# Attention scores from the projections themselves, by plain 4-byte products over 32 rows, two heads at a time

### What does this kernel compute?

```python
xn = layernorm(x)
q, k, v = heads(xn @ Wq), heads(ctx @ Wk), heads(ctx @ Wv)
scores = einsum('bhqd,bhkd->bhqk', q, k) / sqrt(16)
scores = scores - (1 - mask) * 1e9 - (1 - tril) * 1e9
x = x + tanh(g_x) * merge(softmax(scores) @ v)
xn2 = layernorm(x)
logits = xn2 @ Wg
# the top 2 of 8 experts, weighted by the softmax of the two logits
x = x + tanh(g_f) * sum_e weight_e * ((silu(xn2 @ W1[e]) * (xn2 @ W2[e])) @ W3[e])
```

### What does the change do?

The queries and keys are no longer split and restacked. The keys are copied once from PSUM, in 4 bytes. The queries are copied twice, each time with a scale per row: one copy has the second 16 rows of each 32 at zero, the other the first 16. A head's score product is then plain 4-byte over 32 rows, which hold the head and a neighbour whose query rows are zero. The columns of the projection weights are arranged so that heads n and n + 1 (n even) lie in different groups of 32 rows. The scores of both are issued at step n, in turn into the two banks, once the masks of the two heads before are done. The split passes and all restacking DMAs go; the first round's expert load waits for two weight loads instead of for the restacking.

```diff
-            q_stack = [asb(f"q_stack{i}", [P, HEADS // 2, S], fp32r) for i in range(2)]
-            k_stack = [asb(f"k_stack{i}", [P, HEADS // 2, S], fp32r) for i in range(2)]
+            q_sub = [asb(f"q_sub{i}", [P, 2, KC, S]) for i in range(2)]
+            k_all = [asb(f"k_all{i}", [P, KC, S]) for i in range(2)]
...
-        def stack(engine, parities, dst, parts, copies, part, done):
-            for parity in parities:
-                for r in copies:
-                    rows = slice(64 * parity + DEPTH * r, 64 * parity + DEPTH * (r + 1))
-                    engine.dma_start(dst[rows, :, :].bitcast(fp32).rearrange("p i s -> p (i s)"),
-                                     parts[part][64 * parity:64 * (parity + 1), :, :].bitcast(fp32)
-                                     .rearrange("p k s -> p (k s)")).then_inc(done, 16)
 
...
-                if nxt:
-                    parities = range(2) if now else range(1)
-                    passed(k_upper, b + 2)
-                    stack(sp, parities, k_stack[1 - par], k_parts, (0, 2), 0, k_stacked)
-                    passed(k_out, b + 2)
-                    stack(sp, parities, k_stack[1 - par], k_parts, (1, 3), 1, k_stacked)
...
-                if nxt:
-                    passed(q_upper, b + 2)
-                    stack(sp, parities, q_stack[1 - par], q_parts, (0, 1), 0, q_stacked)
-                    passed(q_out, b + 2)
-                    stack(sp, range(2), q_stack[1 - par], q_parts, (2, 3), 1, q_stacked)
...
-            def upper_queries(q):
+            def even_queries(q, par):
+                act.wait_ge(q_scale_made, 4)
                 act.wait_ge(q_full, q + 1)
-                act.activation(q_parts[0][:, :, :], halves(ps_XQ), ACT.Copy, scale=SCALE).then_inc(q_upper, 1)
-            def upper_keys(q):
+                act.activation(q_sub[par][:, 0, :, :], halves(ps_XQ), ACT.Copy, scale=q_scale[:, 0:1]).then_inc(q_even_out, 1)
+            def copy_keys(q, par):
                 act.wait_ge(k_full, q + 1)
-                act.activation(k_parts[0][:, :, :], halves(ps_CK), ACT.Copy).then_inc(k_upper, 1)
+                act.activation(k_all[par][:, :, :], halves(ps_CK), ACT.Copy).then_inc(k_out, 1)
 
...
+            def query_scales():
+                dve.tensor_scalar(row_i[:, 1:2], row_i[:, 0:1], DEPTH, None, ALU.bitwise_and).then_inc(q_scale_made, 1)
+                dve.wait_ge(q_scale_made, 1)
+                dve.tensor_copy(row_odd[:, :], row_i[:, 1:2]).then_inc(q_scale_made, 1)
+                dve.wait_ge(q_scale_made, 2)
+                dve.tensor_scalar(q_scale[:, 0:1], row_odd[:, :], -SCALE / DEPTH, SCALE, ALU.mult, ALU.add).then_inc(q_scale_made, 1)
+                dve.tensor_scalar(q_scale[:, 1:2], row_odd[:, :], SCALE / DEPTH, None, ALU.mult).then_inc(q_scale_made, 1)
             def arrange(arranged, raw, loaded):
                 dve.wait_ge(loaded, 16)
                 for k in range(KC):
                     for dc in range(KC):
-                        src = raw[:, k, dc * P:(dc + 1) * P].rearrange("p (j c d) -> p c d j", c=2, j=4)
-                        dst = arranged[:, k, dc * P:(dc + 1) * P].rearrange("p (c d j) -> p c d j", c=2, j=4)
+                        src = raw[:, k, dc * P:(dc + 1) * P].rearrange("p (s j d) -> p j s d", s=2, j=4)
+                        dst = arranged[:, k, dc * P:(dc + 1) * P].rearrange("p (j s d) -> p j s d", s=2, j=4)
                         dve.tensor_copy(dst, src).then_inc(aranged, 1)
 
...
-            def lower_keys(q):
-                dve.wait_ge(k_upper, q + 1)
-                dve.tensor_tensor(k_parts[1][:, :, :], halves(ps_CK), k_parts[0][:, :, :], ALU.subtract).then_inc(k_out, 1)
-            def lower_queries(q):
-                dve.wait_ge(q_upper, q + 1)
+            def odd_queries(q, par):
+                dve.wait_ge(q_even_out, q + 1)
                 dve.sem_inc(passed_dve, 1)
-                dve.scalar_tensor_tensor(out=q_parts[1][:, :, :], in0=halves(ps_XQ), scalar=SCALE,
-                                         in1=q_parts[0][:, :, :], op0=ALU.mult, op1=ALU.subtract).then_inc(q_out, 1)
+                dve.tensor_scalar(q_sub[par][:, 1, :, :], halves(ps_XQ), q_scale[:, 1:2], None, ALU.mult).then_inc(q_odd_out, 1)
 
...
-            def scores(b, par, n):
+            def score_pair(b, par, n):
                 if n == 0:
-                    pe.wait_ge(q_stacked, STACK * b + STACK - Q_POOL)
-                    pe.wait_ge(k_stacked, STACK * b + STACK - K_POOL)
-                    pe.wait_ge(q_stacked_pool, Q_POOL)
-                    pe.wait_ge(k_stacked_pool, K_POOL)
-                pe.wait_ge(masked, HEADS * b + n + 1)
-                rows64, i = slice(64 * (n % 2), 64 * (n % 2) + 64), n // 2 % 4 * KC + n // 8
+                    pe.wait_ge(q_even_out, b + 1)
+                    pe.wait_ge(q_odd_out, b + 1)
+                    pe.wait_ge(k_out, b + 1)
+                pe.wait_ge(masked, HEADS * b + n + 2)
+                c, sub = n // 8, n // 4 % 2
                 for t in range(QT):
-                    ins = pe.matmul(ps_S[n % 2][:, t * S:(t + 1) * S], q_stack[par][rows64, i, t * P:(t + 1) * P],
-                                    k_stack[par][rows64, i, :], start=True, stop=True)
-                ins.then_inc(s_full, 1)
+                    for h in range(2):
+                        rows32 = slice(32 * (n % 4 + h), 32 * (n % 4 + h) + 32)
+                        ins = pe.matmul(ps_S[h][:, t * S:(t + 1) * S], q_sub[par][rows32, sub, c, t * P:(t + 1) * P],
+                                        k_all[par][rows32, c, :], start=True, stop=True)
+                        if t == QT - 1:
+                            ins.then_inc(s_full, 1)
 
...
-                    if now:
-                        scores(b, par, n)
+                    if now and n % 2 == 0:
+                        score_pair(b, par, n)
```

More of the change, by code:

```diff
@@ L81, in flamingo_moe @@
         neg_half = sb("neg_half", [P, QT])
+        row_i = sb("row_i", [P, 2], i32)
+        row_odd = sb("row_odd", [P, 1])
+        q_scale = sb("q_scale", [P, 2])
         count_i = sb("count_i", [P, P], i32)
@@ L115, in flamingo_moe @@
             cT = asb("cT", [P, KC, S])
-            q_parts = [asb(f"q_parts{i}", [P, KC, S], fp32r) for i in range(2)]
-            k_parts = [asb(f"k_parts{i}", [P, KC, S], fp32r) for i in range(2)]
             key_pen = asb("key_pen", [P, S])
@@ L211, in flamingo_moe @@
         c_full, c_out = sem("c_full"), sem("c_out")
[L212 to L215, removed]
+        q_full, q_even_out, q_odd_out = sem("q_full"), sem("q_even_out"), sem("q_odd_out")
+        k_full, k_out = sem("k_full"), sem("k_out")
+        q_scale_made = sem("q_scale_made")
         v_full, v_out = sem("v_full"), sem("v_out")
@@ L246, in flamingo_moe @@
         FREE_ROWS, FREE_X, FREE_UV, FREE_H, FREE_Y, FREE_YB = RB, 1, 2, 1, 2, 1
-        CONSTS_ATTN, CONSTS = 5, 17
+        CONSTS_ATTN, CONSTS = 6, 18
         LOOPED = TILES // RB * RB - RB
@@ L254, in flamingo_moe @@
         LOAD_C, LOAD_X = 1, 13
-        STACK = 16 * 2 * 4
-        Q_POOL, K_POOL = 16 * 2, 16 * 4
         LAG = 3
@@ L351, in one_round @@
                     if not now:
-                        sp.wait_ge(q_stacked, STACK - Q_POOL)
+                        passed(loaded_wv, 16 * 2)
                     load_expert(b + 1)
@@ L375, in _ @@
             const(pool.memset(neg_half[:, :], -0.5))
+            const(pool.iota(row_i[:, 0:1], pattern=[[0, 1]], base=0, channel_multiplier=1))
             const(pool.memset(causal[:, :, :], 0.0))
@@ L391, in one_round @@
                                        key_pen[:, :].unsqueeze(1).to_broadcast([P, QT, S]), ALU.add).then_inc(penalty_made, 1)
[L392 to L399, removed]
                 if prev and (now or nxt):
@@ L562, in one_round @@
                         if n == KEYS[1]:
-                            upper_keys(b + 1)
+                            copy_keys(b + 1, 1 - par)
                         if n == NORMS:
@@ L566, in one_round @@
                         if n == QUERIES[1]:
-                            upper_queries(b + 1)
+                            even_queries(b + 1, 1 - par)
                         if n == VALUES_COPY:
@@ L774, in one_round @@
                                 arrange(wq_sb, wq_raw, loaded_wq)
-                        if n == KEYS[1] + 1:
-                            lower_keys(b + 1)
                         if n == QUERIES[1] + 1:
-                            lower_queries(b + 1)
+                            odd_queries(b + 1, 1 - par)
                     if prev:
@@ L802, in one_round @@
                         top_two(slice(0, TT - QT))
+            query_scales()
             one_round(-1, 1, prev=False, now=False)
@@ L1033, in norms2_in @@
                 if nxt:
-                    pe.wait_ge(q_out, q + 3)
+                    pe.wait_ge(q_even_out, q + 3)
+                    pe.wait_ge(q_odd_out, q + 3)
                 elif q > B - 2:
```

### Where does the old version spend its time?

One profiled execution on the slowest core, in us unless ns is written; L12 is line 12 of the kernel. 1 busy time (PEld: TensorE's weight loads), 2 busy tenths in 40 slices (PEclk: granted clock), 3 DMA queues, 4 the chain that ended last, 5 costly groups with the idle time before them and its releaser, 6 DMA issues. The chain is left out here.

```text
span 543.2 us, 10046 instructions
## 1 busy us (share of the span) xinstructions
PE 506.5 (93%) x2722; PEld 342.1 (63%) x2723; DVE 285.0 (52%) x934; ACT 236.6 (44%) x522; POOL 175.5 (32%) x237
## 2 busy tenths in 40 slices
PE   7599999999999999999969999999999999999980
PEld 5476777777677777766757556556656655655560
DVE  4076777878787878797690323322322332332230
ACT  2067777777877787885100222222222222222220
POOL 5320111111111202010183055455445545545422
PEclk9779999999999999999986999999999999999996
DMA  6979797979799897900101023223222222322311
GB/s 165 154 190 151 165 139 211 130 214 129 208 134 224 118 220 97 214 20 21 40 0 30 19 40 48 48 39 47 49 39 41 46 48 39 48 48 39 47 23 19
DMA packets 37415, 50.24 MB, mean 93 GB/s; under 512 B 4944, under 2 KB 24016, under 8 KB 37392
## 3 DMA queue, kind: packets, MB, share of 16 engines
q1 hardware_dynamic: 24752, 34.23, 33.2%
q0 software_dynamic: 7824, 11.15, 12.9%
q10 hardware_dynamic: 4816, 4.59, 2.9%
HBM read 23.73 MB, written 9.44 MB: 61 GB/s over the span
## 5 line engine op out<-in xcount | busy, mean ns | idle before, releaser
L1136 PE MATMUL bank<-w_sb,rowsT 128*128 x312 | 147.3, 595 | 0.8 <-ACT rowsT L613 0.7
L535 ACT ACTIVATE probs<-probs,neg_max 128x256 f32<-128x256 f32 x256 | 114.9, 504 | 3.1 <-DVE neg_max L696 2.2
L696 DVE CUSTOM_DVE_ANT_0 probs<-bank,penalty 128x256 f32<-128x256 f32 x256 | 97.5, 419 | 30.7 <-PE bank L990 24.5
L893 DVE TENSOR_TENSOR hid<-bank,sig 128x512 f32<-128x512 f32 x39 | 27.0, 692 | 150.7 <-ACT sig L605 150.7
L462 POOL DMA_INDIRECT out_rows<-y,scatter_col x39 | 62.2, 1594 | 72.8 <-DVE y L900 68.4
L613 ACT ACTIVATE rowsT<-bank 128x256 f32<-128x256 f32 x39 | 15.0, 384 | 159.6 <-PE bank L1126 159.6
L1136 PEld LDWEIGHTS bank<-w_sb,rowsT 128*128 128x128 f32 x312 | 55.5, 190 | 43.2 <-issue 41.7
L1002 PE MATMUL bank<-ident,probs 128*128 128x128 f32 x512 | 80.1, 280 | 0.0
L1152 PE MATMUL bank<-w_sb,hidT 128*128 x312 | 73.7, 380 | 0.9 <-ACT hidT L609 0.9
L990 PE MATMUL bank<-k_stack,q_stack 64*128 64x256 f32 x256 | 64.7, 336 | 7.9 <-DMA q_stack<-q_parts 7.9
L1002 PEld LDWEIGHTS bank<-ident,probs 128*128 128x128 f32 x512 | 59.4, 143 | 19.9 <-issue 13.2
(11 more groups left out here) (137 smaller groups left out, 532.0 us busy)
## 6 DMA issues: line engine op xcount, KB each, us to landing
w_sb<-in_L_ffn_W SPq DMA_DIRECT2D x24, 512.0 KB, 7.0
q_stack<-q_parts SPq DMA_DIRECT2D x62, 128.0 KB, 5.0
k_stack<-k_parts SPq DMA_DIRECT2D x60, 128.0 KB, 5.3
out_rows<-x_res SPq DMA_DIRECT2D x8, 256.0 KB, 3.9
xn_rows<-xn_b SPq DMA_DIRECT2D x8, 256.0 KB, 5.4
c_in<-in_ctx ACTq DMA_DIRECT2D x7, 256.0 KB, 3.0
x_in<-in_x ACTq DMA_DIRECT2D x7, 256.0 KB, 6.7
mask_in<-in_mask_BxS_ik ACTq DMA_DIRECT2D x7, 128.0 KB, 6.9
```

The source lines that it names most:

```text
L535: ins = act.activation(probs[:, n % NSM, t, :], probs[:, n % NSM, t, :], ACT.Exp, bias=neg_max[:, n % NSM, t:t + 1], scale=-1.0)
L696: ins = dve.tensor_tensor_reduce(out=probs[:, n % NSM, t, :], in0=ps_S[n % 2][:, t * S:(t + 1) * S], in1=penalty[b_par][:, t, :], scale=1. ...
L1136: ins = pe.matmul(dst[par][:, :], rowsT[:, par, k * P:(k + 1) * P], w[:, bass.ds(e * (KC * H) + k * H, H)], start=k == 0, stop=k == KC - 1)
```

### What were the times without the change?

| | |
|---|---|
| median of 3 runs | 547.92 us (544.53 to 548.3) |
| profiled execution, span | 543.2 us |
| TensorE busy | 506.5 us (93%) |
| VectorE, ScalarE, GpSimd busy | 285.0, 236.6, 175.5 us |
| score products (L990) | 64.7 us busy, 256 records |
| packets of the queue q1, most of them the restacking's | 33.2% of 16 engines' span |

### What was predicted before the run?

It took TensorE, which never idles once attention has started, to bound the kernel. 548 us plus 9 (products) minus 9 (start) plus 1 (stalls) gave near 549, lowered to 547 for possible full overlap; range 534 to 590.

### Did it help?

Run time went up by 1.0%.

| | before | after |
|---|---|---|
| median of 11 runs | 546.39 us | 550.65 us |
| ratio after to before, 95% interval | | 1.0102 (1.0075 to 1.0128) |
| span of the profiled execution | 543.2 us | 548.5 us |
| TensorE busy | 506.5 us | 509.6 us |
| VectorE busy | 285.0 us | 283.7 us |

The account below looks back on a forecast made before the run.

Parts of the forecast that it names:

- 9 us more for the score products: Attention: a pair of heads' score products takes 1.0 us instead of 0.86, adding 0.14 us to each of 64 pairs.
- 9 us less at the start: Before the first scores: the 6.7 us wait for restacked queries goes; estimated 9 us saved, part of it by the clock.
- 1 us of stalls: Attention pairs: each pair now waits for both masks, which mostly fits beside TensorE's other work; 1 us added.
- 2 us off for the chance that two heads overlap fully: Score products: full overlap (minus 6 us) held about as likely as 1.0 us a pair, so near 549 became 547.
- about 1.9 us of VectorE after the scores, against 2.1 to 3.1 us of TensorE's other work per pair: Each attention pair: VectorE's wait for both masks mostly fits beside TensorE's other work, leaving 1 us in all.
- 6 us less in all if the overlap were full: Score products: if two heads overlap fully, a pair costs about 0.9 us instead of the assumed 1.0.
- The rival of 608 us: Score products: two heads don't overlap, 1.08 us more for each of 64 pairs, about 608 us; no separate chance given.
- The transfers: Attention rounds: the later restacking and its DMAs were already hidden, so no saving was counted for their removal there.

### Why was the prediction wrong?

It said 547 us, about no change: 9 us more for the score products, 9 us less at the start, 1 us of stalls, and 2 us off for the chance that two heads overlap fully. The kernel took 550.65 us against 546.39 (ratio 1.0102, interval 1.0075 to 1.0128), which is inside its range and on the other side.

**The main cause.** Scores issued two heads at a time wait for both masks of the pair before. This ties TensorE and VectorE into a cycle: scores of a pair, mask, what VectorE has between the masks, second mask, next scores. Over seven rounds of the attention TensorE idled 9.45 us where it had idled 1.60, and 8.1 us of that is the wait for the masks. Its busy time grew by 5.55 us. The start gave 7.1 us back and the end 1.0. By this sum, an estimate from the two profiles, the products alone would have left the kernel 2.5 us faster; with the 7.85 us of idle time it is 5.3 us slower.

A run with four more probability buffers and VectorE's side work between the masks cut short, TensorE's products left as they were, separates the two in the five rounds that hold a full round's work. Such a round took 28.81 us before, 30.37 after and 29.50 with the cut, and TensorE idled 0, 0.67 and 0 us in it. So the cycle costs 0.87 us a round, and the products cost 0.69. The kernel with the cut took 543.85 us, ratio 0.9931 (0.9909 to 0.9954). That it is below 1 is in part due to other work that the cut shortens: behind the attention it took 284.5 us, and the kernel before 287.6.

**The step that failed** is "about 1.9 us of VectorE after the scores, against 2.1 to 3.1 us of TensorE's other work per pair", from which it took that the masks mostly fit and put 1 us for stalls. It measured 7.85 us in the seven rounds, and round 0 waits too (1.11 us before its second pair). What it left out:

- Work between the masks. The 1.9 us counts only the two masks (four passes of 0.42 us). Between them VectorE gates the outputs (two reciprocals and two products, from 120.23 to 121.51 in the trace) or normalises the rows for the router (0.74 us).
- The buffers. The mask of the second head waits for transposes that TensorE makes only behind the pair's scores. With four more buffers this wait of VectorE fell from 8.8 to 0.9 us, TensorE's for the masks from 8.1 to 6.4, and a full round from 30.37 to 30.13 us.
- The last sequence. With no next sequence TensorE has less other work per pair, and the waits grow from at most 0.32 us each to as much as 1.32. The last two of the seven stretches hold 4.5 of the 7.85 us.

It named both chains' lengths as averages, where each pair has to fit by itself.

Pairing brings the waits with any products. The old kernel with its old products, only issued in pairs, waited 16.0 us for the masks in the seven rounds, where it had not waited for them. There a pair took 0.44 us in place of 0.86 and TensorE's busy time fell by 18.9 us, yet the rounds grew by 3.6 us. The masks are not all of that: 6.4 us were waits for restacked queries, and the mean granted clock was 0.96 in place of 1.00. In its two full rounds at a clock of 1.00 TensorE had 3.8 us less to do, and the round took 28.17 and 28.38 us in place of 28.81.

**The products** were sized nearly right, by the wrong parts. Forecast was 0.14 us more per pair, from a part overlap, and 6 us less in all if the overlap were full. The overlap is full, and nothing came of it, because its price was wrong: a pair takes 1.06 us where 0.9 was forecast for full overlap. One head issued alone also takes 1.06 us, and a kernel with all heads alone took 643.74 us, part of it by a lower granted clock. The 0.20 us more per pair (1.06 against 0.86) makes 12.8 us for 64 pairs. About 0.10 us a pair came back, since half as many changes between score products and others are left; that was not foreseen. The net is 0.10 a pair, 6 us rather than 9. The rival of 608 us, no overlap at all, fell.

That weights for other rows can be loaded beside running products is in the Trainium skill ("TensorE: Matmul & The Clock Gate", The mechanism): weight loads overlap running products only where the row group differs. This case's trace agrees as far as it goes: four records in one group of 32 rows took 1.06 us, eight in two groups the same.

**The start** was right in its mechanism: the first scores came at 18.82 us in place of 26.25, and at the first output transposes 7.1 us were left of it (58.4 against 65.5), where 9 were forecast. In between, before ran at a mean granted clock of 0.88 and after at 1.00. The stretch from the first scores to those transposes took 39.3 us before and 39.6 after, although 1.37 full rounds would be 2.1 us longer; so I estimate that the clock gave back some 2 us.

**The transfers** that went were off the path in the rounds, as forecast: before, TensorE never idled in a full round. The sum of the profile: 7.1 us less up to round 1's output transposes, 13.4 more in seven rounds (7.85 of idle and 5.55 of busy time), 1.0 less after: 5.3 us more, against 4.3 in the medians. That 547 came so near is in part luck: the stalls were 7 us too low, the products 3 us too high.

What stays open: why a chain of 4-byte records over 32 rows takes 0.265 us a record where the projections over 128 rows take 0.215 to 0.24. No run separated the weight load from the products. Why the granted clock fell in some rounds and not in others of the same kernel was not tested either.

### What carries over to other kernels?

When two units of work are joined so that they share one wait, look for the cycle that this closes: add up the longest way around it for each pair, side work and waits for buffers included, and compare pair by pair, not with averages. Do it for the last rounds too, where the other work that covers the wait runs out. An overlap that makes the bound engine cheaper is worth little beyond the point where that cycle is the bound: in the old kernel issued in pairs a full round at the full clock lost 3.8 us of TensorE's work and became 0.4 to 0.6 us shorter. Moving side work within the cycle didn't shorten it here: with the last sequence's side work moved behind the second mask a full round took 30.14 us, against 30.13. And work that is moved may have a deadline of its own; moving all of it made the kernel 2.8% slower than the one before the change.

### What did the runs show of the hardware?

- Products of two heads in different rows of the array and different banks overlap completely when issued in turn: eight 4-byte records over 32 rows in 1.06 us where four take 1.06, and four fp32r records over 64 rows in 0.44 us where two take 0.43. (Each figure is from one start to the next.)
- The price of a group depends on what stands beside it: four transposes 0.44 or 0.53 us, a projection's two products 0.86 or 0.97 us.
- The granted clock fell to 0.50, the lower level of 1.2 GHz, while TensorE was busy 5.00 of 5 us. This was in the kernel with lone heads, where the 32-row products took 1.06 us in every step; the same products in pairs ran the seven rounds at 1.00. The low clock costs a lot: full rounds of the kernel with lone heads took 38.82 us at a mean granted clock of 1.00 and 48.39 at 0.79, for the same work. The Trainium skill ("TensorE: Matmul & The Clock Gate", Why this matters for your kernels) advises against idle gaps between bursts of products. Here a fall came with no gap in the profile, so the measurement says that being busy was not enough.
